# Lookup rows stored in the order in which the second weight matrix reads them

**Profiler page.** One profiled execution on the slowest core, in us unless ns is written; L12 is line 12 of the kernel. 1 busy time (PEld: TensorE's weight loads), 2 busy tenths in 40 slices (PEclk: granted clock), 3 DMA queues, 4 the chain that ended last, 5 costly groups with the idle time before them and its releaser, 6 DMA issues.

```text
span 1130.0 us, 15916 instructions; the slowest of 8 cores (1125.5 to 1130.0 us)
## 1 busy us (share of the span) xinstructions
PE 1051.4 (93%) x5659; PEld 553.4 (49%) x5728; DVE 660.0 (58%) x666; ACT 367.0 (32%) x451; POOL 253.0 (22%) x433
## 2 busy tenths in 40 slices
PE   2699999999999999999999897489999999999996
PEld 1466666666665444454444443134444444444442
DVE  3165557555745888888888797775643364220022
ACT  4433333333333333332434332022441144113200
POOL 4221222212211323143222042122320132000000
PEclk9999999999999999999999999699999999999998
DMA  9846666655466789987998378634331232111011
GB/s 208 201 73 111 102 93 96 103 85 75 75 103 108 145 158 198 193 196 165 222 196 222 100 217 250 178 137 147 108 113 57 93 113 93 38 75 38 1 57 74
DMA packets 64909, 141.76 MB, mean 125 GB/s; under 512 B 5904, under 2 KB 22288, under 8 KB 64832
## 3 DMA queue, kind: packets, MB, share of 16 engines
q1 hardware_dynamic: 41792, 98.79, 28.4%
q0 software_dynamic: 23040, 41.95, 26.8%
HBM read 157.43 MB, written 25.23 MB: 162 GB/s over the span
## 4 chain that ended last, share of the span: by engine, by line
PE 82%; DVE 7%; DMA 4%; issue 4%; ACT 2%; POOL 2%; DVEq 0%; SPq 0%; POOLq 0%; ACTq 0%
PE G L661 50%; PE Op L716 15%; PE Hp L702 14%; DVE w2t L866 3%; DMA xs<-xin 2%; PE T L615 1%; DMA S<-w 1%; DMA S<-xo 1%; ACT Sb L1014 1%; DVE bnb L758 1%; PE Tb L642 1%; DVE bnb L759 1%; DVE S L832 0%; POOL chs L482 0%; DVE S L812 0%
## 5 line engine op out<-in xcount | busy, mean ns | idle before, releaser
L661 PE MATMUL G<-y1A,wb 128*128 128x347 bf16 (+2 forms) x1920 | 294.0, 314 | 0.7 <-ACT y1A L983 0.7
L661 PE MATMUL G<-y1B,wb 128*128 128x512 bf16 (+2 forms) x1317 | 278.4, 370 | 1.4
L716 PE MATMUL Op<-w2t,h 128*128 128x512 bf16 x1003 | 224.7, 383 | 23.7 <-DVE w2t L866 22.4
L661 PEld LDWEIGHTS G<-y1A,wb 128*128 128x128 bf16 x1920 | 187.1, 98 | 103.0 <-issue 2.6
L702 PE MATMUL Hp<-y2T,w1t 128*128 128x512 bf16 x1003 | 223.4, 381 | 2.0 <-ACT h L1096 0.9
L786 DVE TENSOR_TENSOR gb<-gb,v 128x2048 f32<-128x2048 f32 x64 | 146.7, 2293 | 127.4 <-ACT gb L1053 94.2
L661 PEld LDWEIGHTS G<-y1B,wb 128*128 128x128 bf16 x1344 | 131.1, 98 | 144.0
L716 PEld LDWEIGHTS Op<-w2t,h 128*128 128x128 bf16 x1024 | 100.8, 99 | 144.8 <-issue 27.8
L795 DVE TENSOR_TENSOR acc<-acc,gb 128x1040 f32<-128x1040 f32 (+1 forms) x128 | 158.0, 1234 | 18.4 <-DVE gb L786 5.9
L501 POOL DMA_DIRECT2D wb<-wg x160 | 88.1, 551 | 344.3 <-PE G L661 339.3
L702 PEld LDWEIGHTS Hp<-y2T,w1t 128*128 128x128 bf16 x1024 | 100.3, 98 | 121.3 <-issue 3.7
(11 more groups left out here) (69 smaller groups left out, 578.6 us busy)
## 6 DMA issues: line engine op xcount, KB each, us to landing
wb<-wg POOLq DMA_DIRECT2D x160, 256.0 KB, 5.4
HX<-w SPq DMA_DIRECT2D x38, 512.0 KB, 8.2
xs<-xin SPq DMA_DIRECT2D x17, 512.0 KB, 7.4
an_d<-an SPq DMA_DIRECT2D x16, 512.0 KB, 5.9
S<-xo SPq DMA_DIRECT2D x16, 512.0 KB, 4.0
S<-an_d SPq DMA_DIRECT2D x16, 512.0 KB, 5.4
x_d<-S SPq DMA_DIRECT2D x16, 512.0 KB, 2.6
S<-x_d SPq DMA_DIRECT2D x16, 512.0 KB, 3.3
```

The costliest lines, as they stand in the source:

```text
L661: t = e.matmul(G[g % 2][:, b * 512:b * 512 + n], wb[g % NW][:, ko * 128:(ko + 1) * 128], src[:, ko * w + c:ko * w + c + n], start=(ko == 0 ...
L716: t = e.matmul(Op[i % 2][:, oh * 512:(oh + 1) * 512], h[:, ko * 512 + sub * 128:ko * 512 + (sub + 1) * 128], w2t[:, ko * D + oh * 512:ko * ...
```

**Timings so far.**

| | us |
|---|---|
| Time, median of 3 | 1131.99 (1131.42 to 1132.11) |
| The profiled execution's own time | 1131.59 |
| Its span, slowest core | 1130.0 (cores 1125.5 to 1130.0) |
| TensorE matmuls busy | 1051.4 (93%) |
| VectorE busy | 660.0 (58%) |
| ScalarE busy | 367.0 (32%) |
| GpSimd busy | 253.0 (22%) |

**Reference program.**

```python
SHIFTS = (-32, -16, -4, -1, 1, 4, 16, 32)

def attn(x, gate_W, value_W, gamma, beta):          # x: (2, 8192, 1024)
    v = einsum('bld,ed->ble', x, value_W)
    stacked = stack([v] + [roll(v, -s, axis=1) for s in SHIFTS], axis=2)
    gates = sigmoid(einsum('bld,ed->ble', x, gate_W)).reshape(B, L, 9, D)
    return layernorm(sum(stacked * gates, axis=2)) * gamma + beta

def ffn(x, W1, b1, W2, b2, scale):
    lt = x[:, 1:17, :]                               # 16 lookup rows
    even, odd = lt[:, ::2, :], lt[:, 1::2, :]
    m1 = (even[:, :4, :, None] * odd[:, :4, None, :]).reshape(B, 4096, 1024)
    m2 = (even[:, 4:, :, None] * odd[:, 4:, None, :]).reshape(B, 1024, 4096)
    h = einsum('bsd,hd->bsh', x, W1) + scale * einsum('bsd,bhd->bsh', x, m1) + b1
    h = gelu(h)
    return einsum('bsh,oh->bso', h, W2) + scale * einsum('bsh,boh->bso', h, m2) + b2

x = x + layernorm(attn(layernorm(x), ...))
x = x + layernorm(ffn(layernorm(x), ...))
```

**Patch.** Three things change.

- The scaled lookup rows are stored to DRAM twice: as they are (rows 0 to 15) and with the 1024 elements permuted from (256, 4) to (4, 256) (rows 16 to 31). The rows for w2t are loaded from the second copy, and the VectorE instruction reads them with stride 1 in place of stride 4. One ScalarE activation makes the permuted copy.
- In memory y1B takes the place of v, gb and acc, and these move up, so that acc no longer lies in w2t's range. The first block of w2t waits for the last add instead of the last transpose of the accumulator.
- The fourth row for w2t goes to S[4] instead of S[0]. Its load is issued after tile 21 instead of after tile 26, and waits for the store and the normalization that use S[4]. That normalization, y2(5), is issued on ScalarE after gelu 19 instead of 27, and the load of S[4] that follows waits for all 32 blocks.

```diff
-    y2ls_d = nc.dram_tensor("y2ls_d", [16, D], F32, kind="Internal")
+    y2ls_d = nc.dram_tensor("y2ls_d", [32, D], F32, kind="Internal")
...
-        v = [at(f"v{i}", 88064 + 4352 * i, [128, WB], F32) for i in range(2)]
-        gb = [at(f"gb{i}", 96768 + 8352 * i, [128, 2 * GW], F32) for i in range(2)]
-        acc = [at(f"acc{i}", 113472 + 4160 * i, [128, 1040], F32) for i in range(2)]
-        y1B = at("y1B", 130048, [128, KO * WB], BF16)
+        y1B = at("y1B", 88064, [128, KO * WB], BF16)
+        v = [at(f"v{i}", 105472 + 4352 * i, [128, WB], F32) for i in range(2)]
+        gb = [at(f"gb{i}", 114176 + 8352 * i, [128, 2 * GW], F32) for i in range(2)]
+        acc = [at(f"acc{i}", 139136 + 4160 * i, [128, 1040], F32) for i in range(2)]
...
-                    if i == 5:
-                        e.wait_ge(s_w2u, 31)
+                    if i <= 6:
+                        e.wait_ge(s_w2u, 31 if i == 5 else 32)
...
                 elif n == 7:
-                    e.wait_ge(s_w2u, 24)
-                e.dma_start((HX[3] if b else S[0])[:, :],
-                            _ap(y2ls_d, 2 * n * D, [[0, 128], [1, D]])).then_inc(s_e[b], 16)
+                    e.wait_ge(s_x1[0], 48)
+                    e.wait_ge(s_y2, 6)
+                row = 2 * n if n < 4 else 16 + 2 * n
+                e.dma_start((S[4] if n == 7 else HX[3] if b else S[0])[:, :],
+                            _ap(y2ls_d, row * D, [[0, 128], [1, D]])).then_inc(s_e[2 if n == 7 else b], 16)
...
-                    e.wait_ge(s_ys, 1)
-                    e.dma_start(y2ls_d.ap()[:, :], S[4][0:16, :]).then_inc(s_yst, 16)
+                    e.wait_ge(s_ys, 2)
+                    e.dma_start(y2ls_d.ap()[0:16, :], S[4][0:16, :]).then_inc(s_yst, 16)
+                    e.dma_start(y2ls_d.ap()[16:32, :], S[0][0:16, :]).then_inc(s_yst, 16)
...
-            for i in range(18, 27):
+            for i in range(18, 22):
                 load_w2(i)
             load_e(7)
-            for i in range(27, 32):
+            for i in range(22, 32):
                 load_w2(i)
...
                 if i == 0:
                     e.wait_ge(s_gmm, NG)
-                    e.wait_ge(s_tf, F["acc", 15, 1] + 1)
+                    e.wait_ge(s_add, adds(79))
                 if qt == 0:
-                    e.wait_ge(s_e[j == 1], (48, 48, 64, 80)[j])
+                    e.wait_ge(s_e[(0, 1, 0, 2)[j]], (48, 48, 64, 16)[j])
...
-                row = HX[3] if j == 1 else S[0]
+                row = (S[0], HX[3], S[0], S[4])[j]
...
-                                       _ap(row, 0, [[D, 128], [1, 4], [4, 256]]), oddT[:, c:c + 1],
+                                       _ap(row, 0, [[D, 128], [256, 4], [1, 256]]), oddT[:, c:c + 1],
                                        _ap(W2BUF[b], 0, [[D, 128], [256, 4], [1, 256]]),
                                        MUL, ADD).then_inc(s_w2u, 1)
...
+                e.activation(_ap(S[0], 0, [[D, 16], [256, 4], [1, 256]]),
+                             _ap(S[3], 0, [[D, 16], [1, 4], [4, 256]]), AF.Identity,
+                             scale=cst[0:16, 4:5]).then_inc(s_ys, 1)
...
-                if mg == 27:
+                if mg == 19:
                     y2(5)
```

More of the change, by code:

```diff
@@ L174, in build_nc @@
         s_yst = sem("s_yst")
-        s_e = [sem(f"s_e_{i}") for i in range(2)]
+        s_e = [sem(f"s_e_{i}") for i in range(3)]
         s_w1s = [sem(f"s_w1s_{i}") for i in range(3)]
@@ L297, in load_cx @@
                 if i == 1:
-                    e.wait_ge(s_yst, 16)
+                    e.wait_ge(s_yst, 32)
                 elif 2 <= i <= 4:
```

**Effect.** The edit saved 1.3% of the run time.

The time went from 1132.05 to 1118.01 us by the medians; the ratio is 0.9866, 95% interval 0.9859 to 0.9874. In some executions of every kernel some cores show a lower granted clock and take longer; the ratios leave these executions out, but the one profiled after the change has two such cores (2 and 3, at 0.966 and 0.967, with spans of 1132 us), so what follows is read from core 4, the core of the rows of before, and from the six cores that agree.

What follows compares the result with a forecast made beforehand. TensorE bounds nearly everywhere, except its 22.4 us wait for w2t, which VectorE sets. With loads then limiting, the blocks end at 707 us and the wait shrinks to about 7: 15.3 us gained, 1116.5 us, within 1110 to 1123.

Steps and rivals of the forecast that it cites:

- The price of a block: In the 32 VectorE blocks of w2t: 1.28 us each instead of 2.04, so 24.3 us less VectorE work.
- The loads as the new limit: Behind the last accumulator's store: 15.7 MB from 647.87 us at 280 GB/s, 56 us, last load near 704 us.
- The earlier first block: At the start of w2t's blocks: first two may start about 638.1 us instead of 643.54, 5.4 us for VectorE alone.
- The fourth row's own buffer: In w2t's blocks on VectorE: the 6.0 us wait for the last row goes, counted in VectorE's end near 686.6 us.
- Slow matmuls after the wait: TensorE's 35 matmuls in 9.77 us after the w2t wait: if shorter after a shorter wait, up to 1 us back.
- The counter-case: W2 loads at 209 GB/s, last block near 725 us, earlier ScalarE normalization stalling gelus: 1135 us; chance of slower 0.02.

**Why the prediction was right.**

**Main cause.** The 15.2 us came out of one wait of TensorE for the combined second weight matrix, from a mean of 23.2 us to 6.7 us over eight cores. VectorE's blocks cost 1.28 us instead of 2.04 us once the row was read at stride 1, and that alone, put on the kernel before, gave a ratio of 0.9892 (0.9876 to 0.9908), 12.2 of the 15.2 us.

**The price of a block, taken from a sister instruction.** The prediction took 1.28 us from the instruction that builds the first combined matrix, which has the same form and sizes but reads its row contiguously. A block measured 1.28 us, with the whole change and with the order of the row changed alone. The Trainium skill, page "SBUF — State Buffer", section "Door 1: The DMA port swizzle", says that SBUF has lines of 16 bytes and that an access to a new line at every step pays a penalty. Stride 4 of float32 is 16 bytes, so each element lies on a line of its own, and the trace agrees that this costs: 2.04 against 1.28 us. The same section counts a stride of four float32 elements as still free; here it costs 0.76 us a block, and the measurement decides. Which stride is the first to cost was not tried.

**The loads as the new limit.** The prediction said that VectorE would be done at 687 us if it were alone, that the loads would not follow, and that the last block would end near 707 us with TensorE waiting 7 us. The mechanism was right. The rate assumed was 280 GB/s; on core 4, 288 GB/s passed between 648 and 703 us with the DMA engines 94% busy. With half of every tile's bytes left out, and all other work in place, the wait disappeared and the kernel took 1106.9 us. That run shortens each load's time to landing too, so whether the rate or the turn-around of the four load buffers is the limit is shown only by the busy share.

**How close the number came is partly luck.** The forecast was read from core 4 alone. There the last block ended at 702.7 us and not at 707, since the loads ran a little faster than assumed and the 1 to 2 us set aside for the cycling of the buffers were not needed; TensorE also arrived 3 us earlier. That core gained 19.2 us (1130.0 to 1110.8), against 15.3 forecast. On six of the eight cores TensorE restarted at 701.7 to 705.8 us, 17.4 us earlier than before in the mean, and their spans fell by 16.0 us; the slowest core, which is the metric, gained 15.2. Waits of 6.7 us in the mean over eight cores fit the 7 us that were forecast, but the cores differ by more than the 0.3 us between the forecast of 1116.5 and the measured 1116.8 us.

**The earlier first block counted as worth nothing.** The prediction listed its 5.4 us for VectorE alone and left it out of the sum, since most loads are issued behind the accumulator's store at 648 us. With the memory places and the later first block put back, the ratio was 0.9870 (0.9860 to 0.9881) against 0.9866: nothing that can be measured, and at most 2 us.

**The fourth row's own buffer.** The prediction counted it only in VectorE's time. It removed a wait of 6.0 us on VectorE. With it put back the ratio was 0.9883 (0.9865 to 0.9901), and TensorE's mean wait 8.6 instead of 6.7 us: worth about 2 us in the wait, while the time alone leaves 0 to 4 us open. Row buffer and memory places together, without the stride, gave 6.9 us (4.5 to 9.4). That and the 12.2 us of the stride alone make 19.1, more than the 15.2 of all: each part shortens the same stretch until the loads hold it.

**Slow matmuls after the wait: this small term missed.** The prediction allowed up to 1 us back there if the wait got shorter. On core 4, the 63 recorded matmuls after the wait took 16.03 us before, behind a wait of 22.4 us, and 16.03 us after, behind one of 5.8 us, against 13.98 us for the same number at full clock a little later. Over the six cores the mean went from 16.0 to 15.9 us. The 2.05 us stayed whole; it went only in the run with half the bytes, in which TensorE did not wait at all.

**The counter-case.** The prediction's way to end slower was loads at 209 GB/s with the earlier normalization stalling the gelus. The rate was not that low. The stall is real but did not occur here, as TensorE waits for no gelu on any core: with the blocks at stride 4 and the rest of the change in place, ScalarE stood 10.88 us before that normalization and TensorE 8.44 us behind it on core 4, and the kernel took 1125.1 us. The cheap blocks are what keeps the earlier place of the normalization from costing anything that shows.

**What to carry to other kernels.**

When an engine that prepares operands ends last, price its new duration from an instruction of the same form elsewhere in the trace, then find what stands behind it: here the sum had to stop at the time that the remaining bytes need, at the rate that the trace shows while the DMA engines are nine tenths busy. Several improvements of one stretch don't add up once the next limit is reached (12.2 and 6.9 us gave 15.2 us), and an earlier start of the consumer was worth nothing measurable where its loads started when they did before. A broadcast row can be stored once in the order of its reader: here the extra copy and store are included in the 12.2 us gained.

**What the runs showed of the hardware.**

The stride also slowed GpSimd, which I had not expected. Its operations on 128x1 elements run while VectorE builds blocks. The same scale operation on core 4, first with blocks at stride 4 and then with the change:

```profile
676.09 5.22 POOL L492 TENSOR_SCALAR chs<-chs,cst 128x1 f32<-128x1 f32 x1 [0.18 <-POOL chs L485]
```

```profile
666.71 0.80 POOL L492 TENSOR_SCALAR chs<-chs,cst 128x1 f32<-128x1 f32 x1 [0.18 <-POOL chs L485]
```

On all eight cores this operation takes 3.3 to 3.4 or 5.2 to 5.4 us with blocks at stride 4 (in the kernel before, and with the rest of the change in place) and 0.80 us with the change. With half of each tile's bytes left out it took 1.84 us on all eight, also beside blocks of 1.28 us, which there follow one another with hardly a pause. Once the blocks were done, it took 0.34 us in the kernel before. Between 648 and 703 us GpSimd was busy 18.95 us before and 7.05 us after, for eight and six operations. The Trainium skill, page "SBUF — State Buffer", section "Who interferes with whom", says that a VectorE instruction with two SBUF inputs contends with a GpSimd instruction that reads SBUF, over a shared pair of ports that only one of them can hold at a time. The blocks have two such inputs. The trace agrees in direction, as the operations grow with the blocks, but 5.22 us is more than two blocks of 2.04 us, so if this is the cause, the operation waited for more than one. No run took the contention away by itself, so the link is read from the traces and not isolated.

The second surprise is that the price of TensorE's lower clock after a wait did not follow the length of the wait: 2.05 us behind 5.8 us as behind 22.4 us on core 4. The first two lines below are of the kernel before, the last two of the kernel after; the third number from the end is the granted clock.

```profile
722.40:726.60 4.20, 4.19 (x10) 1.44 (x11) 2.32 (x4) 0.00 (x0) 0.76 (x1) 0.50 0.62 170
726.60:738.40 11.80, 11.75 (x54) 5.19 (x53) 7.69 (x12) 0.00 (x0) 3.60 (x8) 1.00 0.71 194
```

```profile
702.80:707.00 4.20, 4.18 (x10) 1.45 (x11) 1.72 (x4) 0.00 (x0) 0.16 (x1) 0.50 0.89 282
707.00:719.00 12.00, 11.80 (x54) 5.19 (x53) 8.37 (x12) 0.06 (x1) 4.18 (x8) 1.00 0.52 160
```

After either wait ten matmuls passed in 4.2 us at the lower of the two levels (0.50, 1.2 GHz), and the rest at the full one (1.00, 2.4 GHz). In the stretch from 693 to 730 us after the change the granted clock was 0.91 on core 4 and 0.82 on core 5, which had waited 8.2 us and whose next 64 matmuls took 15.22 us in place of 13.98, behind a second wait of 2.2 us. Core 0 waited 2.9 us at the same place and ran its 64 in 13.98 us; no run shows what made the difference. Core 5 was also the slowest of the six, at 1116.3 us.
